# Attention loop: the next item's scores are issued ahead of the front batch, the exponentials ahead of the front bank's copies

### What is the reference?

```python
qh = (layernorm(x) @ Wq.T + bq).reshape(B, L, 16, 8)
kh = (ctx @ Wk.T + bk).reshape(B, S, 16, 8)
vh = (ctx @ Wv.T + bv).reshape(B, S, 16, 8)
scores = jnp.einsum('blhe,bshe->bhls', qh, kh) * tau + delta
a = jax.nn.softmax(scores / sqrt(8), axis=-1)
out = jnp.einsum('bhls,bshd->blhd', a, vh).reshape(B, L, 128)
x = x + out @ Wo.T + bo
```

### Which lines change?

On ScalarE the two exponentials of item t move from behind the three copies out of the front bank to ahead of them. On TensorE the scores of item t+1 move from behind the front batch to ahead of it. No instruction is added, removed or resized, and every wait keeps its value.

```diff
--- before.py
+++ after.py
@@ -987,6 +987,13 @@
                         act.wait_ge(heads_psum, n + 1)
                         after(act, front_psum, fronts(n + 3))
                         s.activation(heads[n % 2][:, :], b_heads[:, 0:T], ACT.Copy).then_inc(heads_ready, 1)
+                    n = t
+                    if valid(n):
+
+                        for h in range(2):
+                            act.wait_ge(shifted, 2 * n + h + 1)
+                            e = exps[n % EB][:, 8 * h:8 * h + 8, :]
+                            s.activation(e, e, ACT.Exp, scale=scale).then_inc(exps_ready, 1)
                     if t >= -3:
                         act.wait_ge(front_psum, fronts(t))
                     n = t + 3
@@ -1002,13 +1009,6 @@
                         last = s.activation(r.x[:, n, :], b_front[:, YY], ACT.Copy)
                     if t >= -3:
                         last.then_inc(front_taken, 1)
-                    n = t
-                    if valid(n):
-
-                        for h in range(2):
-                            act.wait_ge(shifted, 2 * n + h + 1)
-                            e = exps[n % EB][:, 8 * h:8 * h + 8, :]
-                            s.activation(e, e, ACT.Exp, scale=scale).then_inc(exps_ready, 1)
                     if valid(m):
                         take_pT(m, 2)
                         take_pT(m, 3)
@@ -1043,24 +1043,6 @@
                     if valid(n):
                         weigh(n, 2)
                         weigh(n, 3).then_inc(heads_psum, 1)
-                    if t >= -3:
-
-                        after(pe, front_taken, fronts(t) - 1)
-                        n = t + 3
-                        if valid(n):
-                            pe.wait_ge(xn_ready, n + 1)
-                            last = m_.transpose(b_front[:, XN], xn[n % 2][:, :], r.ident[:, :])
-                        n = t + 2
-                        if valid(n):
-                            last = m_.matmul(b_front[:, QT], Wq[:, :], xnT[n % 2][:, :], start=True, stop=True, skip_group_check=True)
-                        n = t - 5
-                        if valid(n):
-
-                            pe.wait_ge(heads_ready, n + 1)
-                            m_.matmul(b_front[:, YY], heads[n % 2][:, :], Wo[:, :], start=True, stop=False, skip_group_check=True)
-                            m_.matmul(b_front[:, YY], r.ones3[:, :], bias("bo"), start=False, stop=False, skip_group_check=True)
-                            last = m_.matmul(b_front[:, YY], r.ident[:, :], r.x[:, n, :], start=False, stop=True, skip_group_check=True)
-                        last.then_inc(front_psum, 1)
                     n = t + 1
                     if valid(n):
 
@@ -1075,6 +1057,24 @@
                             last = m_.matmul(b_scores[:, g, SC], r.ones_rows[rows, :], spread(r.delta3[rows, n, :], 1, Q4),
                                              start=False, stop=True, skip_group_check=True)
                         last.then_inc(scores_psum, 1)
+                    if t >= -3:
+
+                        after(pe, front_taken, fronts(t) - 1)
+                        n = t + 3
+                        if valid(n):
+                            pe.wait_ge(xn_ready, n + 1)
+                            last = m_.transpose(b_front[:, XN], xn[n % 2][:, :], r.ident[:, :])
+                        n = t + 2
+                        if valid(n):
+                            last = m_.matmul(b_front[:, QT], Wq[:, :], xnT[n % 2][:, :], start=True, stop=True, skip_group_check=True)
+                        n = t - 5
+                        if valid(n):
+
+                            pe.wait_ge(heads_ready, n + 1)
+                            m_.matmul(b_front[:, YY], heads[n % 2][:, :], Wo[:, :], start=True, stop=False, skip_group_check=True)
+                            m_.matmul(b_front[:, YY], r.ones3[:, :], bias("bo"), start=False, stop=False, skip_group_check=True)
+                            last = m_.matmul(b_front[:, YY], r.ident[:, :], r.x[:, n, :], start=False, stop=True, skip_group_check=True)
+                        last.then_inc(front_psum, 1)
                     if valid(m):
                         turn(m, 2)
                         turn(m, 3)
```

More of the change, by code:

```diff
@@ L1045, in _ @@
                         weigh(n, 3).then_inc(heads_psum, 1)
+                    n = t + 1
+                    if valid(n):
+                        after(pe, front_taken, fronts(n - 2))
+                        pe.wait_ge(k_wide_ready, n + 1)
+                        after(pe, shifted, 2 * n)
+                        for g in range(4):
+                            rows = slice(32 * g, 32 * g + 32)
+                            m_.matmul(b_scores[:, g, SC], qT[n % 2][rows, :], k_wide[n % 2][rows, :, :], start=True, stop=False, skip_group_check=True)
+                        for g in range(4):
+                            rows = slice(32 * g, 32 * g + 3)
+                            last = m_.matmul(b_scores[:, g, SC], r.ones_rows[rows, :], spread(r.delta3[rows, n, :], 1, Q4),
+                                             start=False, stop=True, skip_group_check=True)
+                        last.then_inc(scores_psum, 1)
                     if t >= -3:
@@ L1063, in _ @@
                         last.then_inc(front_psum, 1)
-                    n = t + 1
-                    if valid(n):
[L1067 to L1077, removed]
                     if valid(m):
```

### What did one profiled run look like?

How to read it: one execution, slowest core, us unless ns; L and a number is a source line. 1 busy time by engine, 2 the same in 40 slices (tenths; PEclk the granted TensorE clock), 3 DMA queues, 4 the chain that set the end, 5 groups by cost and what they waited for, 6 DMA issues and landing times. The chain is left out here.

```text
span 740.3 us, 15878 instructions
## 1 busy us (share of the span) xinstructions
PE 555.9 (75%) x5293; PEld 452.5 (61%) x5294; DVE 494.2 (67%) x1317; ACT 368.1 (50%) x926; POOL 390.7 (53%) x496
## 2 busy tenths in 40 slices
PE   2894998748999963489998266999805799983696
PEld 1683988725777742257777264788702577763595
DVE  4976566658988797499886660455455998866132
ACT  2361755334878620357876032555403687850363
POOL 5723333257775410577744673366616886537144
PEclk9996899955999975569999578999955899995699
DMA  4194000099940000993000112222130000012231
GB/s 138 44 337 165 1 1 0 1 154 167 164 67 2 2 0 0 210 229 78 2 2 1 34 53 60 59 79 73 45 113 0 1 18 2 15 31 100 72 96 42
DMA packets 58021, 49.20 MB, mean 66 GB/s; under 512 B 5256, under 2 KB 52046, under 8 KB 57947
## 3 DMA queue, kind: packets, MB, share of 16 engines
q1 hardware_dynamic: 53262, 39.81, 25.1%
q0 software_dynamic: 3872, 7.40, 2.9%
q10 hardware_dynamic: 816, 1.07, 0.5%
HBM read 20.19 MB, written 28.13 MB: 65 GB/s over the span
## 5 line engine op out<-in xcount | busy, mean ns | idle before, releaser
L906 POOL TENSOR_TENSOR at_exps<-at_exps,at_rtotal 128x1232 f32<-128x1232 f32 x48 | 107.9, 2248 | 70.8 <-DVE at_rtotal L962 70.5
L975 ACT ACTIVATE at_pT<-banks 77x512 f32<-77x512 f32 x192 | 103.9, 590 | 31.1 <-PE banks L1025 31.1
L1025 PE MATMUL banks<-ident,at_exps 128*77 128x128 f32 x768 | 109.0, 287 | 6.8 <-ACT at_pT L975 5.7
L1025 PEld LDWEIGHTS banks<-ident,at_exps 128*77 128x77 f32 x768 | 88.4, 153 | 33.7 <-issue 26.0
L948 DVE TENSOR_REDUCE at_mx<-banks 128x16 f32<-128x1232 f32 x48 | 68.9, 1436 | 43.4 <-PE banks L1075 43.3
L954 DVE TENSOR_TENSOR at_exps<-banks,at_mx 128x616 f32<-128x616 f32 x96 | 72.3, 795 | 1.6
L961 DVE TENSOR_REDUCE at_total<-at_exps 128x16 f32<-128x1232 f32 x48 | 68.5, 1426 | 2.6 <-ACT at_exps L1011 2.6
L1011 ACT ACTIVATE at_exps<-at_exps 128x616 f32<-128x616 f32 x96 | 64.3, 718 | 6.0 <-DVE at_exps L954 6.0
L1579 POOL DMA_INDIRECT gf_y_rows<-gf_y,gf_target x46 | 45.2, 983 | 40.5 <-DVE gf_y L1699 27.2
L1072 PE MATMUL banks<-at_k_wide,at_qT 32*128 32x308 f32 x384 | 47.0, 564 | 24.0 <-DVE at_exps L954 24.0
L1032 PE MATMUL banks<-at_pT,at_v_wide 77*32 77x128 f32 x1536 | 62.8, 282 | 0.0
(11 more groups left out here) (397 smaller groups left out, 1362.0 us busy)
## 6 DMA issues: line engine op xcount, KB each, us to landing
gf_scratch<-blank SPq DMA_DIRECT2D x19, 520.0 KB, 13.4
sf_scratch<-blank SPq DMA_DIRECT2D x9, 1028.0 KB, 18.9
gf_rows<-gf_scratch SPq DMA_DIRECT2D x23, 130.0 KB, 2.2
sf_rows<-sf_scratch SPq DMA_DIRECT2D x19, 128.5 KB, 2.1
raw_L_W<-in_L_ffn_W SPq DMA_DIRECT2D x1, 2048.0 KB, 10.0
L_W<-in_L_ffn_W SPq DMA_DIRECT2D x2, 1024.0 KB, 13.2
at_exps<-gf_y_rows SPq DMA_DIRECT2D x4, 512.0 KB, 5.6
L_We<-in_L_ffn_We SPq DMA_DIRECT2D x1, 1024.0 KB, 5.8
```

Of the source, the lines that this page charges most:

```text
L906: p_.tensor_tensor(e[:, :, :], e[:, :, :], spread(rtotal[n % 2][:, :], 2, S), ALU.mult).then_inc(probs_ready, 1)
L975: s.activation(pT[:, Q4 * k:Q4 * k + Q4, :], b_pT[k % 2][0:S, :], ACT.Copy).then_inc(pT_ready, 1)
L1025: last = m_.transpose(b_pT[k % 2][0:S, T * i:T * i + T], exps[n % EB][:, Q4 * k + i, :], r.ident[:, :])
```

### How long did it take before?

| | before |
|---|---|
| time, median of 3 runs | 744.31 us |
| profiled execution, its time / its span | 742.01 us / 740.3 us |
| TensorE / VectorE / ScalarE / GpSimd busy, whole span | 75% / 67% / 50% / 53% |
| TensorE, VectorE, ScalarE, GpSimd busy in 350 to 360 us (second attention) | 9.62, 8.80, 7.88, 8.44 us of 10 |
| granted TensorE clock in 160 to 170, 180 to 190, 190 to 200 us | 0.50, 0.79, 1.00 |
| idle time of TensorE before L1025 (turns) / L1072 (scores), all three calls | 6.8 us / 24.0 us |
| starts of the first turns of three steps in a row, first attention | 197.45, 202.79, 208.13 us |
| end of VectorE's subtraction that ScalarE's exponentials at 200.85 us read | 198.69 us |
| mean of one: L948 maxima, L954 subtraction (two for each item), L961 sums | 1436, 795, 1426 ns |
| reciprocal L962 / moments L259 and L262 for four items, in one step of four | 0.25 / 0.81 + 0.38 us |

### Faster or slower?

The kernel now needs 1.6% less time.

The changed kernel takes 731.35 us (median of 4 runs, 730.72 to 731.87), against 743.35 us for the kernel before (4 runs in the same comparison, 741.19 to 744.92). The ratio is 0.9836, with a 95% interval of 0.9810 to 0.9863: 1.6% faster, 12.0 us. The forecast was 737.5 us with a range down to 733.5, so the direction was right and the gain is 12.0 us where 6.8 us were forecast.

What follows compares the result with a forecast made beforehand. TensorE was taken as nearly the bound, held only by a 0.19 us wait in a loop through ScalarE. About 35 full-clock steps times 0.19 us gave 6.6 us, the ramp nothing: 737.5 us, 733.5 to 742.0 in 8 of 10 cases.

Steps and rivals of the forecast that it cites:

- the loop: Full-clock attention steps: TensorE's turns, weighing and front batch, then ScalarE's copies, exponentials and one copy; the change breaks it.
- The forecast for the wait: TensorE's wait before the next step's first turn, 0.19 us for ScalarE's copy, goes; about 35 full-clock steps give 6.6 us.
- that a full-clock step falls from 5.34 to 5.15 us: Full-clock steps of the three attention calls: without TensorE's 0.19 us wait, a step falls from 5.34 to 5.15 us.
- this piece: ScalarE's copy of turned probabilities: starts at about 201.7 and frees its bank for TensorE's turns by 202.2.
- in the low-clock ramp I expect nothing: Low-clock ramp: no gain, since the front batch, which filled part of TensorE's wait for VectorE, now stands behind the scores.
- The 0.8 us by which the first scores start earlier: Low-clock ramp: scores come some 0.8 us earlier at first, with no gain expected from it.
- The 0.61 us wait: Low-clock ramp: what was left of TensorE's wait for VectorE, part of which the front batch had filled.
- VectorE follows the step closely but does not set it: Full-clock steps: VectorE needs 5.0 us on average, 1.2 more in one step of four for moments, against 5.15.
- The feared way to a slower kernel: Scores and front batch wait for VectorE's subtraction: 12 us lost in all, near 750 us; slower by over 0.5%: 0.08.
- The buffer wait: VectorE's wait for the last turn (four buffers) takes back some of the slack from earlier scores; no size given.

### Why was the prediction right about the loop and wrong about the size?

**The main cause: the exponentials left the loop that runs from TensorE's front batch through ScalarE back to TensorE's turns (forecast, confirmed).** In a full-clock step ScalarE waited for the front batch, emptied its bank, took the exponentials, and only then copied turned probabilities, for which TensorE's next turns waited. With the exponentials in ScalarE's idle time ahead of the front copies, and TensorE's order left alone, the wait was gone, TensorE was recorded as busy for 20.00 us of 20, a step took 5.11 instead of 5.34 us, and the kernel took 736.56 instead of 743.87 us: 7.3 us less. The whole change brought 12.0 us in its first measurement (731.35 against 743.35 us) and 13.6 in the second (730.23 against 743.87 us). The forecast for the wait was 0.19 us in each of some 35 steps, 6.6 us. The total is near, but by luck, as its factors were not: a step gained 0.23 us by the starts, and only eight steps of each call gained that much. From the sixth distance between successive scores on, a call became 1.9 to 2.0 us shorter, and behind its last scores another 0.56 us (13.27 to 12.71 us until ScalarE's last copy of x), 7.5 us in three calls.

With TensorE's scores ahead of the front batch but ScalarE's order as before, the kernel took 770.57 us in its one run, since the front copies started later and all that stood behind them too; a step took 6.21 us. The two moves are not two gains: the second pays only with the first in place.

**The step that failed first: that a full-clock step falls from 5.34 to 5.15 us, with TensorE's own work taken as fixed.** It fell to 5.00 us. The prediction moved the blocks of TensorE's step but kept each block's duration, 1.03 us for the front batch for instance. The order itself has a price. Before, the order was turns, weighing, front batch, scores, turns, weighing; now scores stand ahead of the front batch, so that the front batch is followed by turns. In the rows the front batch and the turns load weights of 128 rows (128 and 77 columns), the scores of 32 rows, the weighings of 77 rows and 32 columns. In the changed kernel the front batch holds TensorE for 0.94 us (209.06 to 210.00) and the first weight load of the turns behind it runs 0.11 us ahead of their first matmul (209.89 and 210.00). With the old TensorE order, and only ScalarE's changed, the front batch held it for 1.04 us, and the load and the matmul of the turns behind the scores had the same start. Those turns take 0.97 us now (210.00 to 210.97) and took 1.03 us. So TensorE's own work fell from 5.11 to 4.94 us a step: with the new order and ScalarE's old one it is 4.94 us too, 6.21 less a wait of 1.27 us. The Trainium skill, "TensorEngine Tiling (Array Packing)", section Key Properties, states that changing the tiling mode drains TensorE. Counted by the shapes in the rows, the old order has six such changes between the blocks of a step and the new one five, and the trace agrees with the rule: the blocks on both sides of the hand-over that is no longer a change are the ones that became clearly shorter (the turns at the step's start took 1.00 us and 1.03 before). That the drain is the reason was not tested by itself. That TensorE's order brings the gain is shown: two kernels that differ only in TensorE's order from step 5 on took 5.11 and 5.00 us a step, and 736.56 and 734.31 us.

**TensorE's wait was not gone, as forecast, but cut from 0.25 to 0.06 us a step.** The 5.00 us are 4.94 us of own work and 0.06 us of wait, so the loop through ScalarE sets the step again, without the exponentials in it. Whenever TensorE waits in this place, its turns start 0.73 or 0.74 us after ScalarE's copy of turned probabilities, before the change and after it; with ScalarE's order alone they start 0.91 us after it and are not held. The forecast counted 0.5 us for this piece. That did not matter for a step of 5.15 us and does for one of 5.00. The 0.06 us are read from the distances of starts; no run took them away.

**The step that failed second: "in the low-clock ramp I expect nothing" (the ramp is the first steps of a call, with TensorE at 1.2 GHz).** The 0.8 us by which the first scores start earlier were forecast, and measured: 0.83 us. What failed was the next step, that the front batch behind the scores would give them back. It gave back nothing: in the ramp VectorE's maxima, subtraction and the scores between them set 4.84 us a step before and after, and TensorE had over 2 us of idle time (2.34 us before the scores at 172.00 in the changed kernel) in which the front batch, 0.83 us there, finds room on either side of the scores. The 0.61 us wait that the prediction took for the last reserve is 0.63 us after the change. With the old TensorE order kept in the ramp alone the kernel took 734.31 us, and 730.23 us with the new order everywhere, on the same chip; 2.5 of these 4.1 us are the three leads of 0.83 us.

**What each part is worth.** On one chip the kernel went from 743.87 us to 736.56 with ScalarE's order alone, to 734.31 with TensorE's new order from step 5 on as well, and to 730.23 with it everywhere: 7.3, 2.3 and 4.1 us. The calls whose clock rose early give the same parts without the clock: 94.32, 91.86, 91.37 and 90.54 us from first front batch to last copy of x, so 2.46, 0.49 and 0.83 us a call, or 7.4, 1.5 and 2.5 us in three calls, 11.3 in all. Behind the 0.49 us, six steps of the call are shorter by 0.11 or 0.12 us, and the one that is bound by VectorE is longer by 0.23 us.

**What stays open is the rest, above all the moment at which the clock rises.** 11.3 us leave 0.7 us of the first measurement and 2.3 us of the second. In the traces the fifth distances of the three calls sum to 20.3 us before the change and to 18.1 us in both traces of the changed kernel, because the clock rose 18.3 to 24.1 us after the first scores and not up to 27.6 us. With the old TensorE order the sum was 18.6 us in one more trace (only ScalarE's order changed) and 20.8 us in another (the old order kept in the ramp), and the moment moved between calls from run to run of one kernel. Whether the new order makes an early rise likelier cannot be told from so few traces. The parts of the span outside the calls differ between traces too: the first front batch of the first call starts at 153.07 us in one trace of the changed kernel and at 155.03 in the other.

**The rest of the forecast.** That VectorE follows the step closely but does not set it held in all but one full-clock step of each call: in one of the steps in which it takes moments the scores wait for the subtraction, and the step takes 5.35 us. That is 0.35 us in each of three calls, about 1 us not gained. The feared way to a slower kernel, 0.5 us lost in eight steps of a call, did not come. The buffer wait, of which the prediction said that it takes some slack back, appeared (11.8 us of VectorE's idle time before the subtraction is for the turns, none before the change), and the steps with it took 5.00 us.

The range from 733.5 to 742.0 us was too narrow on the fast side, since it was laid around the one wait and left two terms at zero: TensorE's own work in another order, and the lead of the first scores.

### What carries over to other kernels?

When a loop through two engines sets the step, look for work of the second engine whose input is ready early and put it where that engine waits for the first; then see whether the first engine's own work is now what holds the step. Test the halves of such a reordering apart: one alone may be worth most of the gain and the other alone a large loss. Once TensorE has no idle time, the order of its blocks still counts, so read the start-to-start distance of each neighbouring pair of blocks and not only the length of each block. The same distances show a wait that is too short for the idle column: if a piece always starts the same time after what releases it, here 0.73 or 0.74 us after the copy, it is still waiting.

### What did the runs show that I had not expected?

The same instructions on TensorE, recorded as busy throughout, took 5.11 us a step in one order and 5.00 us in the other, and in the second a wait of 0.06 us was hidden in them. And the clock of TensorE rose 18.3 to 24.1 us after the first scores in the six calls of two runs of one program (in the first run late in the first call, in the second late in the other two), which moved a single step by up to 0.9 us.
